# Constant matmuls in four pauses of TensorE, in a four-layer model on eight cores

**Profile.** How to read it: one execution, slowest core, us unless ns; L and a number is a source line. 1 busy time by engine, 2 the same in 40 slices (tenths; PEclk the granted TensorE clock), 3 DMA queues, 4 the chain that set the end, 5 groups by cost and what they waited for, 6 DMA issues and landing times. The chain is left out here.

```text
span 1058.4 us, 10303 instructions; the slowest of 8 cores (1054.4 to 1058.4 us)
## 1 busy us (share of the span) xinstructions
PE 634.5 (60%) x2824; PEld 341.4 (32%) x2824; DVE 710.2 (67%) x1943; ACT 490.4 (46%) x1180; POOL 242.2 (23%) x228
## 2 busy tenths in 40 slices
PE   4599488559337987888888885759872000000264
PEld 1467332128213221333333333437661000000154
DVE  4711544350587664999999974695555899999653
ACT  3344157313232557677777741434331666666012
POOL 0000000020000003777777741150000522210100
PEclk9799759769655898899999998779885555555555
DMA  9400500000000000000000000000000000000100
GB/s 265 111 1 1 156 4 1 0 1 1 1 17 13 1 1 1 1 0 1 1 1 0 1 1 1 0 0 1 1 1 1 1 1 0 1 1 0 40 1 10
DMA packets 10225, 16.89 MB, mean 16 GB/s; under 512 B 1836, under 2 KB 4408, under 8 KB 10040
## 3 DMA queue, kind: packets, MB, share of 16 engines
q1 hardware_dynamic: 10168, 16.24, 5.4%
HBM read 15.19 MB, written 0.26 MB: 15 GB/s over the span
## 5 line engine op out<-in xcount | busy, mean ns | idle before, releaser
L1401 POOL TENSOR_TENSOR L_W<-l2a_in_row,l2a_uT 128x512 f32<-128x512 f32 x128 | 164.7, 1289 | 187.1 <-ACT l2a_in_row L1365 182.2
L1585 DVE TENSOR_TENSOR_SCAN L_W<-psum,L_W 128x1024 f32<-128x1024 f32 x64 | 145.9, 2279 | 1.9 <-POOL L_W L1401 1.9
L1940 ACT ACTIVATE l3a_ring<-l3a_pre 128x32 f32<-128x32 f32 x512 | 106.1, 233 | 49.8 <-DVE l3a_pre L1989 49.8
L1989 DVE TENSOR_TENSOR_SCAN l3a_pre<-psum,l3a_ring 128x64 f32<-128x64 f32 x512 | 120.7, 277 | 5.1 <-POOL l3a_ring L1950 0.8
L1263 PE MATMUL psum<-l2a_products,ident 128*128 128x512 f32 x256 | 122.0, 600 | 0.0
L1365 ACT ACTIVATE l2a_in_row<-psum 128x512 f32<-128x512 f32 x128 | 76.5, 597 | 61.3 <-PE psum L1197 61.0
L1197 PE MATMUL psum<-l2a_grouped,l2a_three_hot 96*128 96x512 bf16 x256 | 79.8, 394 | 39.2 <-DVE l2a_products L1594 35.8
L1926 PE MATMUL psum<-turned,l3a_xr 128*128 128x128 f32 x8 | 2.1, 441 | 158.1 <-DVE l3a_xr L2001 158.1
L1373 ACT ACTIVATE psum<-l2a_deltaT,side_by_side 128x511 f32<-128x511 f32 x128 | 88.0, 687 | 0.2
L1594 DVE TENSOR_TENSOR l2a_products<-L_W,psum 128x1024 f32<-128x1024 f32 x64 | 76.3, 1192 | 1.2 <-issue 0.8
L1263 PEld LDWEIGHTS psum<-l2a_products,ident 128*128 128x128 f32 x256 | 49.2, 193 | 40.7 <-issue 32.1
(11 more groups left out here) (539 smaller groups left out, 1273.7 us busy)
## 6 DMA issues: line engine op xcount, KB each, us to landing
side_by_side<-in_side_by_side_dram SPq DMA_DIRECT2D x1, 2321.0 KB
L_W<-in_L_ffn_W_dram SPq DMA_DIRECT2D x1, 2048.0 KB
L_W<-in_L_ffn_wi_dram SPq DMA_DIRECT2D x1, 2048.0 KB, 11.3
l0a_wmod<-in_L_wmod_dram SPq DMA_DIRECT2D x4, 384.0 KB, 10.4
l3b_mask<-_ffn_attention_mask_dram SPq DMA_DIRECT2D x1, 1024.0 KB, 6.4
l2a_grouped<-l2a_parts SPq DMA_DIRECT2D x12, 64.0 KB, 2.0
turned<-in_turned_dram SPq DMA_DIRECT2D x1, 512.0 KB, 8.4
X<-in_L_attn_x_dram SPq DMA_DIRECT2D x1, 256.0 KB, 6.0
```

The lines of the kernel that those rows point to most:

```text
L1401: nc.gpsimd.tensor_tensor(inputs[:, n % OUTS, :], in_row[:, n % ROWS_IN, :], uT[:, :], ALU.mult).then_inc(input_ready, 1)
L1585: nc.vector.tensor_tensor_scan(state[p % 3].rearrange(both), decay[:, rows, :].rearrange(both), inputs[:, rows, :].rearrange(both), 0.0, A ...
L1940: nc.scalar.activation(ring[:, (t + 1) % RING, own, 0], pre[:, own, 1], ACT.Tanh).then_inc(step_done[c], 1)
L1989: nc.vector.tensor_tensor_scan(pre[:, own, :].rearrange(flat), decay[:, own, :].rearrange(flat), ring[:, t % RING, own, :].rearrange(flat) ...
```

**Old kernel.**

- median of 3 runs: 1060.97 us (1060.44 to 1061.06)
- profiled execution: 1060.14 us, span 1058.4 us on core 3
- mean granted TensorE clock, the eight cores: 0.766 to 0.772
- busy: TensorE, VectorE, ScalarE, GpSimd: 634.5, 710.2, 490.4, 242.2 us
- TensorE clock in 40 slices of 26.5 us, tenths: `9799759769655898899999998779885555555555`
- sigmoids of layer 1's scores: 64, mean 595 ns

**Task.**

```python
for layer in range(4):
    h = layernorm(x) * (1 + ca) + sa
    x = x + ga * mixer[layer](h)
    h = layernorm(x) * (1 + cb) + sb
    x = x + gb * ffn[layer](h)
```

**Change tried.** A helper issues fp32 matmuls of the constant `ones` with the constant `count_up` into a bank of PSUM that nobody reads before it is written again. They wait for nothing. Three of 512 columns stand at the beginning of the experts' block, three of 512 ahead of layer 1's wait for the split parts, one of 128 columns before each of the score tiles 4 to 17 of layer 2's attention, and four of 512 at the beginning of layer 2's second half.

```diff
+def pe_fill(nc, m, bank, count, columns=512):
+    for _ in range(count):
+        nc.tensor.matmul(bank[:, 0:columns], m.ones[:, :], m.count_up[:, 0:columns], start=True, stop=True)

@@ layer0_ffn, TensorE
+                pe_fill(nc, m, bank[5], 3)
                 pe.wait_ge(m.ffn0_loaded, m.ffn0_count)
                 pe_transpose_h(pe, nc, m, L, bank[7])

@@ layer1_mixer, TensorE
                     ins.then_inc(qkv_made, 1)
+                pe_fill(nc, m, bank[2], 3)
                 pe.wait_ge(split_ready, 1)
                 for i in range(H):
                     turn(i)

@@ layer2_mixer, TensorE
                 for t in range(TILES + LAG + SET):
+                    if 4 <= t < LAG:
+                        pe_fill(nc, m, bank[7], 1, P)
                     u = t - LAG

@@ layer2_ffn, TensorE
+                pe_fill(nc, m, bank[3], 4)
                 pe_transpose_h(pe, nc, m, L, bank[7])
```

**Outcome.** The kernel needs nearly the same time, 0.48% less.

The changed kernel takes 1055.48 us (median of 20 runs) against 1061.38 us for the kernel before on the same chips: the ratio is 0.9952, with a 95% interval of 0.9932 to 0.9971. The ratio compares fast executions alone, those in which no die was slowed down by a lower clock (17 of 20 with the change, 15 of 20 without). That is 5 to 6 us gained, about half of the 10.5 forecast, and inside the range of 1043 to 1059.

What follows compares the result with a forecast made beforehand. Bound by VectorE's normalisation and splitting first, then TensorE at 1.2 GHz. Experts minus 2, layer 1's attention minus 4, layer 2's attention minus 3, its second half minus 1.5: together minus 10.5, giving 1050.5 us, range 1043 to 1059.

Steps and rivals of the forecast that it cites:

- Fills remove no work and pay only through the clock behind them: All four places: fills sit in TensorE's pauses, remove no work, and can bring the full clock for real matmuls behind.
- Experts, minus 2: Experts' start: three slow fills delay the transposes by about 0.4 us, a full clock afterwards gives back about 2.5.
- Layer 2's second half, minus 1.5: Its start: four fast fills cover 3.4 of 6.6 us of pause; projections gain 3 us if the clock holds.
- Layer 1's attention, minus 4 as the mean of 8 and nothing: Wait before the turning: if the clock survives, turning gains 2 us and first scores 6; if it falls, nothing.
- Layer 2's attention, minus 3: Score tiles: some seven filled tiles lose 1.2 us, then the clock rises and the second pass starts faster.
- first seven tiles of the second pass: Layer 2's attention: these tiles, 1.28 us each before, were to take 0.7 at the risen clock.

**Why the prediction was right in its direction and wrong in its size.**

The main cause of the gain is the clock that the fills at two block starts raise ahead of real, TensorE-bound work. With these two alone the kernel took 0.9964 of the time before; with the experts' fills alone 0.9975, with those of layer 2's second half alone 0.9968. With only the fills inside the two attentions it took 0.9998.

The forecast of 10.5 us was a sum of four terms, and 7 of it hung on the two attentions. These two terms failed; one of the others was of the right size and one too small.

- *Fills remove no work and pay only through the clock behind them.* Right. TensorE was busy 11 us longer on the slowest core and the kernel was 5 to 6 us shorter.
- *Experts, minus 2.* Right in mechanism and, over all profiles, in size. In the changed kernel the stage went from 74.9 to 71.3 us on the median core, 3.6. The clock rose at 44.8 us, under the fills, and the first four real products took 3.68 us; in the profile before they took 5.24 us on core 3, where the clock rose halfway through them, and 6.66 on core 4, where it rose only near their end. But on three cores of the changed kernel the clock fell once more for 3.4 us inside the stage, and they took 72.6 to 73.0. In the four other kernels with these fills, 26 of 32 cores took 72.1 to 73.8 us, about 2 less than before, and with these fills alone the whole kernel gained 2.7 us.
- *Layer 2's second half, minus 1.5, since the clock might not last.* Mis-sized by the hedge, and one premise was off: the fills were taken to run at the full clock. On seven of eight cores the clock fell 0.3 to 1.0 us after the stage had begun, as the fills started. On core 4 they took 5.37 us instead of 3.4, which raised the clock again (655.7) and filled more of the pause: 1.2 us of idleness were left, not 3.2. It then held through the projections on seven of eight cores; on core 0 the fills ran at the full clock (3.67 us), and it fell as the projections began. The stage went from 153.8 to 150.8 us, and to 150.8 also with these fills alone.
- *Layer 1's attention, minus 4 as the mean of 8 and nothing.* This step failed: the outcome was the "nothing". On core 4 the clock outlasted the fills and the remaining 1.6 us of pause, as hoped, and fell 2.5 us into the turning, where copies set the pace and the first whole microseconds showed TensorE busy for 0.54 and 0.73. In this pair of profiles the stage gained 1.3 us (89.9 to 88.6), but no gain of its fill is shown: with this fill the stage took 89.7 us in a kernel filled only in the attentions and 90.2 in one whose layer 1 was that of the changed kernel, and without it 89.2 to 89.5 in three kernels filled elsewhere. With the turning loaded by further fills the clock held to the end of the scores on three cores, and the stage took 84.1 to 84.2 us: about 6 us, where the forecast had 8, were there to be had, at another price. On the five other cores it fell at 140 to 142 us, and the stage took 87.0 to 89.1.
- *Layer 2's attention, minus 3.* This step failed wholly: 388.9 us before and after. The first pass went as forecast in kind: 0.85 us for a tile with its fill at the low clock, then 0.6 at the full one. Then TensorE waited 1.6 us for the shifts and the clock fell at 335, on all eight cores at this place. On core 4 it came back 82.6 us after the beginning of the stage (345.1 less 262.5), where it had come back 82.5 us after it before (351.5 less 269.0). The "first seven tiles of the second pass" hardly saw the full clock. With that pause bridged by further fills the last maximum came 4.3 us earlier, and the clock fell at the attention's end instead: 1.1 us were left at the end of the stage.

The lines behind these readings, in the order of the list: core 4 before; core 4, then core 0 with the change; core 4 with the change (timeline, then stretches).

```profile
48.49 6.66 PE L564 MATMUL psum<-hT,L_W 128*128 128x512 f32 x8
...
651.61 5.37 PE L251 MATMUL psum<-count_up,ones 128*128 128x512 f32 x8 [2.63 <-PEq L1166]
659.05 3.67 PE L251 MATMUL psum<-count_up,ones 128*128 128x512 f32 x8 [2.63 <-PEq L1166]
...
127.62 0.41 PE L718 MATMUL psum<-l1a_identb,l1a_k_split 128*72 128x128 bf16 x4 [1.60 <-DVEq L825]
334.40 0.40 PE L1221 MATMUL psum<-l2a_identb,l2a_shift 128*128 128x128 bf16 x4 [1.63 <-DVEq L1564]
...
334.00:335.00 1.00, 0.60 (x5) 0.28 (x5) 0.81 (x3) 0.16 (x1) 0.00 (x0) 0.95 0.00 0
335.00:336.00 1.00, 0.84 (x3) 0.36 (x3) 0.92 (x3) 0.98 (x2) 0.00 (x0) 0.50 0.00 0
```

- *The sum is one core's.* The time is that of the slowest of eight, and the forecast did not count that. It explains little of the miss. In the 17 runs compared the median core spans 1049.8 us and the slowest 1053.4, with 7.6 us between first and last. The profile before had 1056.9, 1058.4 and 4.0, but one profile is a small sample: in 15 runs of the kernel before on another chip, where it took the same time (1061.45 us), the median core spans 1056.8 us, the slowest 1059.7, and the spread is 5.1. So the median core gained about 7 us and the slowest 5 to 6. In the profiled run core 0 was the slowest: its clock fell from 53 to 56 us (experts 73.0 instead of 71.3), again from 394 to 398 (layer 2's half a 392.2 instead of 388.9), and from 667 to 671; in layer 1 it lost 1.7 us in either half.
- *Are the single slow cores the fills' doing?* Not those of layer 2's attention. A fall of the clock at the end of that attention, worth 3.4 to 4 us, met two of eight cores in the changed kernel and none in the one profile before. It also met one core with only the two starts filled, two with only the experts' and three with only the last: kernels without a fill in that stage. With only the attentions filled it met none. The Trainium skill (TensorE: Matmul & The Clock Gate, "What's actually happening") says that the gate's timing does not restart with the kernel, so that the same kernel changes clock at different points in different runs. The traces agree for cores: in the experts of the changed kernel the clock fell once more at 53.0 us on core 0, at 56.1 on core 1 and not at all on cores 2 to 6, under the same program. That it explains the differences wholly is argued, not shown.

**What to carry to other kernels.**

Put constant matmuls at the end of a pause, right up to a stretch where TensorE alone sets the pace, and measure how long the clock then stays; here the two places of that kind brought 0.36% together and 0.57% by the product of their single ratios, where the whole change brought 0.48%. A fill in front of lightly loaded work, or one that stops before the next wait, brought nothing here: the clock fell again before the work that it was meant for. Check when the full clock returns relative to the start of the stage, not on the time axis. With several cores, look at every core for the stage that lost its clock, and do not take a stage's time from one profile: the experts with the same fills took 71.3 us on some cores and 73 on others.

**What was not expected of the hardware.**

- A chip where six of eight cores were granted 0.81 at most from 641 to 649 us on, throughout layer 2's half b, in three of the four kernels profiled there; in the fourth every core reached 1.00. Layer 2's half b took 154.5 to 157.8 us on them and 149.9 on the two others, with only the two block starts filled. On the other chip the level showed too, for 2 to 15 us at a time.
- The maxima of layer 2 follow each other every 0.69 us while TensorE has 0.50, and every 0.60 us at 1.00 (eight in 4.95 us), although each is recorded as 0.69 us long at either: this suggests that the pace that looked like VectorE's was partly TensorE's, which no run separated.
- A stage without any change (layer 1's half b) is 62.3 or 63.8 us long, before and after, by whether the clock falls for 3 us in it: it did on five cores before and on one after. That alone is worth 1.4 us of the median core's gain in this pair of profiles; with only layer 2's second half filled, seven of eight cores had 62.3 as well, so it cannot be put down to the fills.
